# Attention sums of a step in two parts, and packed words loaded and converted by GpSimd over three chunks

## The diff under test

The sums of a step are made in two halves of 256 columns, one in the middle of the step and one at its end. GpSimd, in place of sync and ScalarE, issues the loads of the packed words and converts them, with three buffers instead of two and at listed places of chunks 1 to 3. The reductions that lead to the scale of wo are placed later.

```diff
+WBUF = 3
+WORD_SLOTS = [(c, m) for c in (1, 2) for m in (0, 2, 3, 5, 7)] + [(3, m) for m in (0, 2, 4, 6)]
...
-        words = sb("words", [P, 2, INTER], U32)
+        words = sb("words", [P, WBUF, INTER], U32)
...
             def stores(c, last=False):
...
-                    e = (c - 1) * QKM + m + 2
-                    if 0 <= e < WORDS:
-                        load_words(e)
...
+            def nibbles(e):
+                pool.wait_ge(unpacked, e + 1)
...
+                nc.gpsimd.tensor_copy(to, src).then_inc(nibbles_ready, 1)
+                if e + WBUF < WORDS:
+                    pool.wait_ge(nibbles_ready, e + 1)
+                    load_words(e + WBUF)
...
             for m in range(QKM):
                 qk_rest(0, m)
+                if m >= QKM - WBUF:
+                    load_words(m - (QKM - WBUF))
             for c in range(1, CH):
                 for m in range(QKM):
                     qk_rest(c, m)
+                    if word_item(c, m) is not None:
+                        nibbles(word_item(c, m))
...
-                nc.scalar.activation(to, src.bitcast(I32), ACT.Copy).then_inc(nibbles_ready, 1)
...
-                    if c == 1 and m == 3:
+                    if c == 1 and m == 7:
                         largest(3)
...
-                    if c == 1 and m == 5:
+                    if c == 2 and m == 5:
                         out_scales()
...
-                    if c == 1 and m in (2, 4):
-                        (turn_max, spread_max)[m // 2 - 1](3)
+                    if c == 1 and m == 5:
+                        turn_max(3)
+                    if c == 2 and m == 2:
+                        spread_max(3)
...
-            def weigh(k):
+            def weigh(k, half):
                 u, s = divmod(k, KTS)
+                cols = slice(half * BANK // 2, (half + 1) * BANK // 2)
...
                 for i in range(HG):
-                    last = nc.tensor.matmul(psV[32 * i:32 * i + VW], va[:, u // QH % 2, s, i * VW:(i + 1) * VW], probs[:, k % 3, TURN.index(i)],
-                                            start=s == 0, stop=s == KTS - 1)
+                    last = nc.tensor.matmul(psV[32 * i:32 * i + VW, cols], va[:, u // QH % 2, s, i * VW:(i + 1) * VW], probs[:, k % 3, TURN.index(i), cols],
+                                            start=s == 0 and half == 0, stop=s == KTS - 1 and half == 1)
...
                 if k > 0:
-                    weigh(k - 1)
+                    weigh(k - 1, 0)
                 if ahead:
                     shifted(k + 1, 2)
                 if r < UNITS * PASS:
                     max_scores(nc, pe, t, n0, n0 // (UPB * PASS), r0 + 1)
                 if ahead:
                     shifted(k + 1, 3)
+                if k > 0:
+                    weigh(k - 1, 1)
```

More of the change, by code:

```diff
@@ L106, in word_loads, with word_item @@
 def word_loads(e):
-    return 16 * sum(max(1, len(word_tiles(i))) for i in range(e % 2, e + 1, 2))
+    return 16 * sum(max(1, len(word_tiles(i))) for i in range(e % WBUF, e + 1, WBUF))
+def word_item(c, m):
+    return WORD_SLOTS.index((c, m)) if (c, m) in WORD_SLOTS else None
 def lead_tiles(m):
@@ L238, in norm_and_qkv @@
         tables_scaled = sem("tables_scaled")
-        words_loaded = [sem(f"words_loaded{i}") for i in range(2)]
+        words_loaded = [sem(f"words_loaded{i}") for i in range(WBUF)]
         unpacked, nibbles_ready = sem("unpacked"), sem("nibbles_ready")
@@ L277, in _ @@
             sp.dma_start(wo32[:, :, :], wo.rearrange("(k p) n -> p k n", p=P)).then_inc(wo_loaded, 16)
[L279 to L289, removed]
             def stores(c, last=False):
@@ L355, in qk_rest, with load_words @@
                 nc.gpsimd.tensor_tensor(parts[:, m % 4, 1], qk32[:, m % 2], parts[:, m % 4, 0], ALU.subtract).then_inc(lo_ready, 1)
+            def load_words(e):
+                if e < GU_ITEMS:
+                    pieces = [(P, qw_gu[e // 2 * P // PACK:(e // 2 + 1) * P // PACK, e % 2 * INTER:(e % 2 + 1) * INTER], slice(0, INTER))]
+                else:
+                    pieces = [(rows_of(f), qw_d[f * P // PACK:(f * P + rows_of(f)) // PACK, :], slice(i * H, (i + 1) * H))
+                              for i, f in enumerate(word_tiles(e))]
+                for rows, src, cols in pieces:
+                    pool.dma_start(words[0:rows, e % WBUF, cols], src.unsqueeze(1).broadcast_to([rows // PACK, PACK, cols.stop - cols.start]))\
+                        .then_inc(words_loaded[e % WBUF], 16)
+            def nibbles(e):
+                pool.wait_ge(unpacked, e + 1)
+                if e < GU_ITEMS:
+                    to, src = t["nib_gu"][:, e, :], words[:, e % WBUF, :]
+                else:
+                    f, n = word_tiles(e)[0], len(word_tiles(e))
+                    rows = rows_of(f)
+                    to, src = t["nib_d"][0:rows, f:f + n, :].rearrange("p f n -> p (f n)"), words[0:rows, e % WBUF, 0:n * H]
+                nc.gpsimd.tensor_copy(to, src).then_inc(nibbles_ready, 1)
+                if e + WBUF < WORDS:
+                    pool.wait_ge(nibbles_ready, e + 1)
+                    load_words(e + WBUF)
             pool.sem_inc(lo_ready, 2)
@@ L430, in chunk @@
                         w_high(1 + m // 4)
-                    e = (c - 1) * QKM + m
-                    if 0 <= e < WORDS:
-                        nibbles(e)
                 if more:
@@ L559, in unpack @@
                 cols = INTER if e < GU_ITEMS else len(word_tiles(e)) * H
-                v.wait_ge(words_loaded[e % 2], word_loads(e))
-                nc.vector.tensor_scalar(words[0:rows, e % 2, 0:cols], words[0:rows, e % 2, 0:cols], t["shift"][0:rows, 0:1], 15,
+                v.wait_ge(words_loaded[e % WBUF], word_loads(e))
+                nc.vector.tensor_scalar(words[0:rows, e % WBUF, 0:cols], words[0:rows, e % WBUF, 0:cols], t["shift"][0:rows, 0:1], 15,
                                         ALU.logical_shift_right, ALU.bitwise_and).then_inc(unpacked, 1)
@@ L637, in _ @@
                             maximum(nc, v, t, 0, r)
-                    e = (c - 1) * QKM + m
-                    if 0 <= e < WORDS:
-                        unpack(e)
+                    if word_item(c, m) is not None:
+                        unpack(word_item(c, m))
                     if c == 0 and m == 0:
@@ L965, in placed @@
                 pe.wait_ge(max_placed[u % 2], u // 2 * (16 * HG) + 16 * HG)
-            def weigh(k):
+            def weigh(k, half):
                 u, s = divmod(k, KTS)
-                pe.wait_ge(ring_free, exp_slot(k, HG - 1) + 1)
-                if s == 0 and u > 0:
-                    pe.wait_ge(pv_copied, u)
+                cols = slice(half * BANK // 2, (half + 1) * BANK // 2)
+                if half == 0:
+                    pe.wait_ge(ring_free, exp_slot(k, HG - 1) + 1)
+                    if s == 0 and u > 0:
+                        pe.wait_ge(pv_copied, u)
                 for i in range(HG):
-                    last = nc.tensor.matmul(psV[32 * i:32 * i + VW], va[:, u // QH % 2, s, i * VW:(i + 1) * VW], probs[:, k % 3, TURN.index(i)],
-                                            start=s == 0, stop=s == KTS - 1)
-                last.then_inc(pv_done, 1)
+                    last = nc.tensor.matmul(psV[32 * i:32 * i + VW, cols], va[:, u // QH % 2, s, i * VW:(i + 1) * VW], probs[:, k % 3, TURN.index(i), cols],
+                                            start=s == 0 and half == 0, stop=s == KTS - 1 and half == 1)
+                if half == 1:
+                    last.then_inc(pv_done, 1)
             placed(0)
@@ L1002, in _ @@
                     shifted(k + 1, 3)
-            weigh(STEPS - 1)
+                if k > 0:
+                    weigh(k - 1, 1)
+            for half in range(2):
+                weigh(STEPS - 1, half)
 def feed_forward_and_out(nc, t, x, ob, sums_dram, rec_dram, out):
```

## The computation

```python
xn = layernorm(x)
q, k, v = heads(xn @ qkvw + qkvb)                       # 3 x 512 columns
attn = heads_back(softmax(q @ k.T / sqrt(16)) @ v) @ ow + ob
w = scale[g_idx] * ((word >> 4 * i & 15) - (zero[g_idx] + 1))   # gate and up: 512 x 2752, down: 1376 x 512
ffn = (silu(xn @ w_gate) * (xn @ w_up)) @ w_down
out = x + attn + ffn
```

## Baseline

| | |
|---|---|
| median of 3 runs | 1221.15 us (1219.84 to 1224.37) |
| profiled execution, its own time | 1224.29 us |
| span of its profile | 1222.5 us |
| PE (TensorE matmul) busy | 1170.4 us, 96% |
| DVE (VectorE) busy | 812.5 us, 66% |
| ACT (ScalarE) busy | 715.6 us, 59% |
| POOL (GpSimd) busy | 277.7 us, 23% |

### One profiled run, no edit

The page is one execution under the profiler, slowest core; times in us unless marked ns, Lnnn a source line. Parts: engine busy times, 40 slices in busy tenths (PEclk is TensorE's granted clock), DMA queues, the critical chain, the costliest instruction groups (busy, mean ns, idle before and its releaser), DMA issues. The chain is left out here.

```text
span 1222.5 us, 17888 instructions
## 1 busy us (share of the span) xinstructions
PE 1170.4 (96%) x6776; PEld 398.8 (33%) x6776; DVE 812.5 (66%) x883; ACT 715.6 (59%) x1312; POOL 277.7 (23%) x296
## 2 busy tenths in 40 slices
PE   7869897999999999999999999989999999999998
PEld 5324332222222222222222222213444444444443
DVE  6762576999999999999999999922521321331231
ACT  2454443888888888888888888883310310320220
POOL 2222141768684342433000000000600000000000
PEclk9989996999999999999999999999999999999999
DMA  8476542234322222122110111005120020020000
GB/s 262 125 206 153 167 122 74 96 105 138 112 81 62 77 79 70 51 64 58 53 38 25 53 45 53 11 18 174 67 87 17 0 77 26 0 69 34 0 0 34
DMA packets 64751, 91.28 MB, mean 75 GB/s; under 512 B 25284, under 2 KB 33764, under 8 KB 64684
## 3 DMA queue, kind: packets, MB, share of 16 engines
q1 hardware_dynamic: 58636, 73.09, 20.3%
q0 software_dynamic: 4240, 16.95, 4.2%
q10 hardware_dynamic: 1808, 0.35, 0.2%
HBM read 64.25 MB, written 25.82 MB: 74 GB/s over the span
## 5 line engine op out<-in xcount | busy, mean ns | idle before, releaser
L137 DVE TENSOR_REDUCE negmax<-psM 128x1 f32<-128x1024 f32 x512 | 603.0, 1219 | 35.6 <-PE psM L128 31.6
L902 ACT ACTIVATE probs<-psE 128x512 f32<-128x512 f32 x1024 | 528.6, 603 | 70.0 <-PE psE L961 70.0
L961 PE MATMUL psE<-qa,ka 50*128 50x512 f16 x1024 | 309.5, 385 | 12.1 <-ACT probs L902 6.5
L128 PE MATMUL psM<-ka,qa 48*128 48x512 f16 x1024 | 293.7, 383 | 2.9 <-DVE negmax L137 2.9
L973 PE MATMUL psV<-probs,va 128*17 128x512 f32 x2048 | 273.5, 601 | 0.0
L961 PEld LDWEIGHTS psE<-qa,ka 50*128 50x128 f16 x1024 | 76.2, 94 | 353.6 <-ACT probs L902 316.5
L1085 ACT ACTIVATE gated<-psG,sc 128x512 f32<-128x512 f32 (+1 forms) x44 | 30.2, 686 | 214.8 <-PE psU L1157 214.8
L1157 PE MATMUL psG<-xT,wgu 128*128 (+1 forms) x528 | 122.8, 383 | 1.8 <-DVEq L1099 1.8
L1157 PE MATMUL psU<-xT,wgu 128*128 (+1 forms) x528 | 121.1, 379 | 0.0
L1169 PE MATMUL psD<-wd,hT 128*128 128x512 f16 (+1 forms) x528 | 115.3, 379 | 0.0
L1106 DVE SCALAR_TENSOR_TENSOR h<-psU,sc,gated 128x512 f32<-128x512 f32 (+1 forms) x44 | 33.0, 750 | 113.1 <-ACT gated L1085 113.1
(11 more groups left out here) (119 smaller groups left out, 731.5 us busy)
## 6 DMA issues: line engine op xcount, KB each, us to landing
qk_dram<-parts SPq DMA_DIRECT2D x32, 256.0 KB, 2.2
sums_dram<-pv_out SPq DMA_DIRECT2D x32, 256.0 KB, 2.0
qa<-qk_dram SPq DMA_DIRECT2D x96, 64.0 KB, 2.3
ka<-qk_dram SPq DMA_DIRECT2D x96, 64.0 KB, 2.3
words<-in_L_ffn_qweight_gu SPq DMA_DIRECT2D x8, 688.0 KB, 5.8
v_dram<-vst SPq DMA_DIRECT2D x16, 272.0 KB, 4.5
va<-v_dram SPq DMA_DIRECT2D x16, 272.0 KB, 3.2
y<-in_L_attn_x SPq DMA_DIRECT2D x4, 1024.0 KB, 11.7
```

The costliest lines, as they stand in the source:

```text
L128: ins = nc.tensor.matmul(t["psM"][:, r % 2, h * BANK:(h + 1) * BANK], qa[row:row + SPLIT, par, pair, q0:q0 + P], ka[row:row + SPLIT, par, ...
L137: nc.vector.tensor_reduce(t["negmax"][:, (r // PASS) % 2, r % PASS:r % PASS + 1], t["psM"][:, r % 2], axis=AX.X, op=ALU.max, negate=True). ...
L902: nc.scalar.activation(probs[:, k % 3, i], psE[:, exp_slot(k, i) % RING], ACT.Exp, scale=HD ** -0.5).then_inc(ring_free, 1)
L961: nc.tensor.matmul(psE[:, ring_slot(exp_slot(k, i))], ka[row:row + AUG, par, pair, s * P:(s + 1) * P], qa[row:row + AUG, par, pair, half * ...
```

## Measured

Change in run time: -3.0%.

The changed kernel takes 1182.78 us (median of 4 runs, 1180.38 to 1192.48) against 1220.99 us: a ratio of 0.9698, 95% interval 0.964 to 0.9755, 38.2 us less.

What follows compares the result with a forecast made beforehand. TensorE was taken to bound the projections and VectorE's row maxima the attention. 1221 - 16 (projections) - 7 (attention) = 1198, plus 4 us allowed for waits in GpSimd's order: 1202 us, range 1184 to 1221.

Steps and rivals of the forecast that it cites:

- 4 us of allowance: Whole kernel: 4 us added back to the forecast time for waits that move into GpSimd's order.
- a stop of 8.4 us for the spread of wo's maximum: Projections: TensorE stands 8.4 us because VectorE reaches the reduction for wo's largest value late; counted as won.
- 3.0 us at a reduced clock behind it: Projections: after that stop 23 TensorE products take 8.01 us instead of 5.0 us; the 3.0 us counted as won.
- 3.4 us for ScalarE's parts: Projections: TensorE waits 3.4 us for ScalarE's halves of q and k, held by conversions of packed words; counted as won.
- 1 us of small waits: Projections: about 1 us of smaller waits counted as won, bringing 14.8 us to 16 us.
- VectorE's row maxima set the pace: Attention: VectorE's row maxima were claimed as the limit, since VectorE is busy 384.98 of 400 us.
- VectorE's recorded idle time: Attention: VectorE idles about 22 us over the 600 us stage; a third, 7 us, was taken as won.
- The cost of the halves: Attention, TensorE: two halves cost about 0.19 us more per step, some 49 us over 256 steps, nearly all hidden behind VectorE.
- the later end of the last sums of a unit: Attention: a unit's last sums finish later and hold ScalarE's copy; a cost given no size.
- The rival that did not come: Attention: halves of 0.70 us make TensorE the limit, adding 38 us: 1243 us; slower by over 0.5% had chance 0.13.

## Review

### Why the direction was right and the size was half

**Outcome.** Faster was forecast, with a chance of 0.79, and the kernel got faster. The time of 1202 us was not met: 1182.78 us is 1.2 us under the range, and the 38.2 us won are twice the 19 us forecast. The main cause of the outcome is the sums of probabilities times v made in two halves: with that part alone the kernel took 1197.1 us against 1222.6 us, 25.5 us less. With the change of the words and of the spread of wo's maximum alone it took 1207.3 us, 15.3 us less. Of the 19 us forecast 12 were in the projections, where the mechanism held as a whole; in the attention the direction came out right by luck, since the halves won in a way that the forecast did not have.

**The projections.** Forecast were 16 us less 4 us of allowance: a stop of 8.4 us for the spread of wo's maximum, 3.0 us at a reduced clock behind it, 3.4 us for ScalarE's parts, 1 us of small waits. This held as a sum: the stage became 14.8 us shorter, those waits are gone, and the products on both sides of wo's reduction run at the full pace. By TensorE's timeline the first chunk after the start went from 46.3 to 35.6 us and the second from 42.4 to 37.2 us. New waits did come, of about the 4 us allowed: over the projections VectorE waited 17.8 us in place of 8.5 us for stores of v, and TensorE, which needs the x that VectorE turns behind them, 5.9 us in place of 1.6 us. Whether GpSimd's new order makes those stores late was not tried, nor how the 14.8 us divide among the single causes. The 14.8 us are from two profiles: over all seven the stage took 199.2 to 201.6 us with the words as before and 183.6 to 189.1 us with GpSimd's.

**What bounds the attention.** The prediction said that VectorE's row maxima set the pace, because VectorE was busy 384.98 of 400 us. This step failed. With the maxima over half the columns, each 0.53 us shorter, a unit of the attention stayed at 19.58 us and the kernel at 1219.0 us. With the exponentials over half the columns the kernel fell to 1188.4 us, though ScalarE had been waiting 0.31 us in seven of eight steps; after the last maximum the step fell by 0.21 us, as much as one of its four exponentials became shorter (0.22 us). The limit was a loop: score, exponential, free score buffer, next score, the whole block of sums, score again, 0.42 + 0.66 + 0.31 + 0.99 = 2.38 us, which is the step. The trace of the kernel before already showed that VectorE was not the limit: after the last maximum, with VectorE idle, the step was still 2.38 us.

**The size of the gain.** The prediction took VectorE's recorded idle time of some 22 us as the most that could be won and a third of it, 7 us, as won; 25.0 us were won. The idle time was the wrong measure. A maximum's record lasts 1.21 us, but where a unit's last sums were made whole again in the changed kernel 20 of them fit into 22.82 us, (22.82 - 1.21) / 19 = 1.137 us from start to start; before the change they came every 1.19 us in a step of 2.376 us. The records touched each other and hid the wait: at 1.137 us the 16 maxima of a unit take 18.19 of its 19.58 us, which leaves 1.39 us in each of 32 units, some 44 us in place of 22 us. The Trainium skill, page "Perfetto Trace Analysis", section "Identifying the Most-Contended Engine", finds the bottleneck engine by occupancy, and counts it for Vector as a fair measure of how near the engine is to its limit. As a measure it came close here, 96% against 18.19 of 19.58 us or 93%; as a sign of the bottleneck this case disagrees, since at 96% a halved reduction left the unit as it was. The Trainium skill, in the section "Optimizing Scalar/DVE Operations" of the same page, says that part of a profiled latency overlaps with the next instruction; the 1.21 and 1.137 us agree.

**The cost of the halves.** Forecast was about 0.19 us more on TensorE per step; the records show 2 x 0.63 = 1.26 us against 1.05 us, 0.21 us. That was right, and it was more than paid, because only one half now stands between a score and the next: the step fell from 2.376 to 2.19 us, and 8 steps from 19.01 to 17.50 us, which over 32 units is 48 us.

**What was given back.** The prediction named the later end of the last sums of a unit (one of 32 groups of 8 steps) as a cost and gave it no size. Per unit beyond its 8 steps the time rose from 19.58 - 19.01 = 0.57 us to 18.81 - 17.50 = 1.31 us, or 23 us in 31 units: 48 - 23 = 25 us. ScalarE waits 0.81 us with its copy of the sums, and TensorE then for ScalarE. Making both halves early in that one step of eight took the wait to 0.15 us, the unit to 18.15 us and the kernel to 0.9534 of the kernel before, in place of 0.9698.

**The rival that did not come.** For the slower outcome each half had to take 0.70 us and TensorE to become the limit by it; a half takes 0.63 us, and TensorE had time to spare, as it waited in the loop for ScalarE's exponentials.

What limits the step of 2.19 us now was read only from the trace: by their records TensorE's scores and halves follow each other without a gap, 0.54 and 0.55 us in turn, with maxima and without. ScalarE is not at its own pace in it: its four exponentials take 2.19 us from step to step, while in the kernel before nine in a row took 4.51 us, (4.51 - 0.60) / 8 = 0.49 us from start to start or 1.96 us for four. No run tried what limits it.

### What to carry to other kernels

Before an engine with a high busy share is taken as the limit, look for a stretch where it has nothing to do, as at the end of a stage where it runs ahead: if the step keeps its length there, the limit is elsewhere, in another engine or, as here, in a loop of several. In such a loop add the durations from one use of a buffer to the next; a block that one engine runs whole inside the loop can be worth splitting even at a higher total cost (here 0.21 us per step). Then look at what waits for the end of the split work, and keep that one instance undivided.

### What the runs showed of the hardware

Records of VectorE's reduction from PSUM overlap: 1.21 us long, yet 1.137 us from start to start, so a busy share of 96% held 0.1 us of unseen waiting in a step of 2.376 us. The float32 sums of four heads, 17 columns of weights each, took 1.05 us with 512 columns streamed and 0.63 us with 256, so 0.2 us of a block's record did not depend on its length; from a block's start to the next score it was 0.99 and 0.55 us, which leaves 0.1 us. An exponential went from 603 to 384 ns when its columns were halved.
